# A transformer block with a ternary feed-forward on eight cores: weight codes one slot later, in rings of their own, and another order of down products

**Profile.** One profiled execution on the slowest core, in us unless ns is written; L12 is line 12 of the kernel. 1 busy time (PEld: TensorE's weight loads), 2 busy tenths in 40 slices (PEclk: granted clock), 3 DMA queues, 4 the chain that ended last, 5 costly groups with the idle time before them and its releaser, 6 DMA issues.

```text
span 2246.1 us, 36712 instructions; the slowest of 8 cores (2209.0 to 2246.1 us)
## 1 busy us (share of the span) xinstructions
PE 2061.1 (92%) x12537; PEld 1048.2 (47%) x12537; DVE 1289.7 (57%) x2135; ACT 974.8 (43%) x1249; POOL 219.9 (10%) x380
## 2 busy tenths in 40 slices
PE   2999999899989999899899999989998999899986
PEld 1545455454545545455544444444444444444442
DVE  3747676554544445453257886565755675665734
ACT  3633333346655656565523433352243234332511
POOL 0000000000010000000100111111111111111110
PEclk9999999999999999999999999999999999999998
DMA  8658878957679677995534546425842584347334
GB/s 191 189 123 266 244 228 236 244 154 204 197 201 228 199 206 196 231 244 152 170 106 148 168 142 202 141 95 182 281 141 89 177 279 131 113 169 271 104 125 157
DMA packets 126915, 411.36 MB, mean 183 GB/s; under 512 B 11632, under 2 KB 40336, under 8 KB 120464
## 3 DMA queue, kind: packets, MB, share of 16 engines
q1 hardware_dynamic: 75264, 213.93, 30.7%
q0 software_dynamic: 51472, 195.08, 30.5%
HBM read 379.60 MB, written 62.91 MB: 197 GB/s over the span
## 4 chain that ended last, share of the span: by engine, by line
PE 71%; DMA 15%; DVE 5%; issue 4%; ACT 3%; DVEq 2%; ACTq 0%; POOL 0%; SPq 0%; POOLq 0%
PE psA L1690 19%; PE psB L1378 15%; PE psB L1690 13%; PE psA L1604 6%; DMA t_sp<-tq 5%; DMA wbuf<-wffl 5%; PE psB L1387 5%; PE psB L1470 3%; PE psA L1451 3%; PE psB L1604 3%; DMA wst_u<-t_sp 2%; PE psT L1587 1%; DMA wv<-wvl 1%; ACT pt L1222 1%; DVE wst_c L827 1%
## 5 line engine op out<-in xcount | busy, mean ns | idle before, releaser
L1222 ACT ACTIVATE pt<-psA,negC 128x1024 bf16<-128x1024 f32 (+1 forms) x320 | 310.6, 978 | 212.5 <-PE psA L1451 135.5
L1387 PE MATMUL psB<-wv,y_fm 128*128 128x512 bf16 x1024 | 248.5, 390 | 23.0 <-ACT y_fm L1197 13.9
L1690 PE MATMUL psA<-wst_u,q1a 128*128 128x512 fp8e4 x1152 | 261.8, 379 | 4.7 <-ACT sn L1345 2.8
L1470 PE MATMUL psB<-vg,pt 128*128 128x129 bf16 x2176 | 182.0, 224 | 68.5 <-ACT pt L1222 47.1
L1378 PE MATMUL psB<-y_fm,wk 128*128 128x512 bf16 x1024 | 240.7, 383 | 3.1 <-DVE nrm L789 2.2
L1378 PE MATMUL psB<-y_fm,wq 128*128 128x512 bf16 x1024 | 241.9, 384 | 0.6 <-DVE dg L806 0.6
L1470 PEld LDWEIGHTS psB<-vg,pt 128*128 128x128 bf16 x2176 | 150.6, 100 | 153.3 <-issue 92.1
L673 POOL DMA_DIRECT2D wst_u<-t_sp x224 | 130.1, 583 | 718.2 <-PE psA L1690 696.0
L1451 PE MATMUL psA<-qh,kh 128*128 128x512 bf16 (+3 forms) x640 | 182.3, 355 | 0.0
L827 DVE TENSOR_REDUCE wst_c<-wbuf 128x1 f32<-128x1024 f32 x128 | 151.5, 1213 | 48.6 <-DMA wbuf<-wffl 48.2
L1690 PEld LDWEIGHTS psA<-wst_u,q1a 128*128 128x128 f16 x1152 | 112.0, 98 | 141.5 <-issue 7.8
(11 more groups left out here) (162 smaller groups left out, 2625.8 us busy)
## 6 DMA issues: line engine op xcount, KB each, us to landing
wbuf<-wffl SPq DMA_DIRECT2D x256, 512.0 KB, 5.9
wst_u<-t_sp POOLq DMA_DIRECT2D x224, 512.0 KB, 4.6
t_sp<-tq SPq DMA_DIRECT2D x32, 896.0 KB, 8.5
xt<-x SPq DMA_DIRECT2D x16, 1024.0 KB, 7.6
xr<-x POOLq DMA_DIRECT2D x16, 1024.0 KB, 7.1
out<-hb SPq DMA_DIRECT2D x16, 1024.0 KB, 7.5
wv<-wvl POOLq DMA_DIRECT2D x16, 512.0 KB, 15.9
wk<-wkl POOLq DMA_DIRECT2D x16, 512.0 KB, 9.3
```

The source lines that it names most:

```text
L1222: e.activation(out=p_t[g % 3][:, 0:w], in_=S2[g % 2][:, 0:w], func=ACT.Exp, bias=negC[:, hd:hd + 1], scale=1.0).then_inc(exp_done, 1)
L1387: mm = e.matmul(bank, y1_fm[:, c * S + t * 128:c * S + (t + 1) * 128], wv[:, c * 512:(c + 1) * 512], start=(c == 0), stop=(c == DC - 1))
L1470: mm = e.matmul(o_view(k)[:, s % 2, :], p_t[g % 3][:, off + s * 128 - q0:off + (s + 1) * 128 - q0], v_heads(hd // 4, kt)[:, hd % 4, 0:129] ...
L1690: mm = e.matmul(bank, lhs[:, (8 * s + c) * 128:(8 * s + c + 1) * 128], wst[:, (i % NSL) * SLW + c * 512:(i % NSL) * SLW + (c + 1) * 512], ...
```

**Old kernel.**

- time, median of 3 runs: 2246.88 us (2242.95 to 2248.57)
- profiled execution, its own time: 2247.62 us
- its span on the slowest core (core 5): 2246.1 us
- spans of all cores: 2209.0 to 2246.1 us
- TensorE matmul busy: 2061.1 us (92%)
- VectorE, ScalarE, GpSimd busy: 1289.7, 974.8, 219.9 us
- mean granted TensorE clock, core 5: 0.974
- DMA: 411.36 MB, mean 183 GB/s

**Task.**

```python
def _layernorm(x, axis=-1, eps=1e-5): ...
def _act_quant(x, bits=8):
    qb = float(2 ** (bits - 1) - 1)
    scale = qb / jnp.clip(jnp.max(jnp.abs(x), axis=-1, keepdims=True), EPS, None)
    return jnp.clip(jnp.round(x * scale), -qb, qb) / scale
def _weight_quant(w):
    s = jnp.clip(jnp.mean(jnp.abs(w)), EPS, None)
    return jnp.clip(jnp.round(w / s), -1.0, 1.0) * s
def _bitlinear(x, w, bits=8):
    return jnp.einsum('bsi,oi->bso', _act_quant(x, bits), _weight_quant(w))

x = L0_attn_X                                   # (8, 2048, 2048) float32
# causal attention, 16 heads of 128, projections Wq, Wk, Wv, Wo with biases
x = x + _layernorm(attn(_layernorm(x)))
h = _bitlinear(_layernorm(x), w_up)             # w_up (4096, 2048)
h = jnp.square(jax.nn.relu(h))
x = x + _layernorm(_bitlinear(h, w_down))       # w_down (2048, 4096)
```

**Patch.** Codes are made one slot after the clip, and the sums two slots after the slot of a group's last clip. The one ring tq becomes two, cb for codes and tb for sums, and the one store of 896 KB in a group becomes one of the three code slices, sent when the group is coded, and one of the four sums. The unit buffers go from four to five. The value weights of the next four heads are loaded in four pieces at slots 0, 3, 5 and 8 of a head instead of all at slot 0. In the first half of the down products (m = 4) the products (2,1) and (4,1) move one place ahead, the turns of the tiles that they need move with them, and two of these tiles are copied out by VectorE alone.

```diff
-      + [(4, k, p) for k, p in ((1, 0), (2, 0), (4, 0), (1, 1), (6, 0), (5, 0), (2, 1), (7, 0), (4, 1),
+      + [(4, k, p) for k, p in ((1, 0), (2, 0), (4, 0), (1, 1), (6, 0), (2, 1), (5, 0), (4, 1), (7, 0),
                                 (6, 1), (5, 1), (3, 0))]
...
-Q2_STAGE_AT = {(51, 0): 0, (53, 1): 1, (54, 0): 2, (55, 1): 3, (55, 3): 4, (57, 2): 5, (59, 1): 6, (60, 1): 7}
-Q2_TR_AT = {(54, 1): 0, (56, 0): 1, (56, 1): 2, (57, 1): 3, (58, 0): 4, (60, 1): 5, (61, 1): 6, (62, 1): 7}
-Q2_DVE_AT = {(53, 0): 0, (55, 0): 1, (55, 2): 2, (56, 0): 3, (57, 1): 4, (60, 1): 5, (61, 1): 6, (62, 1): 7}
-Q2_ACT_AT = {(53, 0): 0, (55, 0): 1, (55, 2): 2, (55, 4): 3, (57, 0): 4, (60, 0): 5, (61, 0): 6, (62, 0): 7}
-Q2_CORR_AT = {(56, 1): 0, (61, 2): 1}
-Q2_SUM_AT = {(56, 2): (0, True), (58, 2): (0, False), (62, 2): (1, True), (62, 3): (1, False)}
+Q2_STAGE_AT = {(51, 0): 0, (53, 1): 1, (54, 0): 2, (55, 1): 3, (55, 3): 4, (57, 2): 5, (59, 1): 6, (60, 0): 7}
+Q2_TR_AT = {(54, 1): 0, (56, 0): 1, (56, 1): 2, (57, 1): 3, (58, 0): 4, (60, 0): 5, (61, 1): 6, (62, 0): 7}
+Q2_DVE_AT = {(53, 0): 0, (55, 0): 1, (55, 2): 2, (56, 0): 3, (57, 1): 4, (59, 2): 5, (60, 1): 6, (61, 1): 7}
+Q2_ACT_AT = {(53, 0): 0, (55, 0): 1, (55, 2): 2, (57, 0): 4, (60, 1): 6, (62, 0): 7}
+Q2_BOTH = (3, 5)
+Q2_CORR_AT = {(56, 1): 0, (60, 2): 1}
+Q2_SUM_AT = {(56, 2): (0, True), (58, 2): (0, False), (61, 2): (1, True), (61, 3): (1, False)}
...
+NWB = 5
...
+WV_AT = (0, 3, 5, 8)
...
+def groups_at(j):
+
+    return [u // 4 for u in quant_range(j) if u % 4 == 3]
...
-    wbuf = [at(f"wbuf{i}", 184320 + 4096 * i, WU) for i in range(4)]
-    tq = at("tq", 147456, 16 * WU, U8)
-    tq16 = tq[:].bitcast(U16)
+    wbuf = [at(f"wbuf{i}", 184320 + 4096 * i, WU) for i in range(NWB)]
+    cb = at("cb", 147456, 8 * WU, U8)
+    tb = at("tb", 155648, 8 * WU, U8)
+    cb16 = cb[:].bitcast(U16)
+    tb16 = tb[:].bitcast(U16)
...
+        def unit_load(v):
+
+            g, k = divmod(v % NWU, 4)
             c = (g % 4) * WU
...
+            if NWB <= v < NWU + NWB:
+                e.wait_ge(wstat_red, v - NWB + 1)
+            elif v >= NWU + NWB:
+                e.wait_ge(qz_done, v - NWU - NWB + 1)
+            e.dma_start(out=wbuf[v % NWB][:], in_=wffl[4 * (g // 4) + k, :, c:c + WU]).then_inc(wu_ld[v % NWB], 16)
+
+        def b_store(g):
+            e.wait_ge(qz_done, 4 * g + 4)
+            c = (g % 4) * WU
+            b = (g % 2) * 4 * WU
+            e.dma_start(out=t_sp[g // 4, 0:3, :, c:c + WU].rearrange("o p f -> p o f"),
+                        in_=cb[:, b + WU:b + 4 * WU].rearrange("p (o f) -> p o f", f=WU)
+                        ).then_inc(b_spilled[g % 2], 16)
 
         def t_store(g):
             e.wait_ge(tt_done, g + 1)
             c = (g % 4) * WU
-            b = (g % 2) * 8 * WU
-            e.dma_start(out=t_sp[g // 4, :, :, c:c + WU].rearrange("o p f -> p o f"),
-                        in_=tq[:, b + WU:b + 8 * WU].rearrange("p (o f) -> p o f", f=WU)
+            b = (g % 2) * 4 * WU
+            e.dma_start(out=t_sp[g // 4, 3:7, :, c:c + WU].rearrange("o p f -> p o f"),
+                        in_=tb[:, b:b + 4 * WU].rearrange("p (o f) -> p o f", f=WU)
                         ).then_inc(t_spilled[g % 2], 16)
 
+        for v in range(NWU + NWB):
+            unit_load(v)
         for u in range(NWU):
-            e.wait_ge(qz_done, u + 1)
-            if u + 4 < NWU:
-                unit_load(u + 4, u % 4)
+            if u + NWB < NWU:
+                unit_load(NWU + NWB + u)
+            if u % 4 == 3:
+                b_store(u // 4)
             if u % 4 == 1 and u >= 4:
                 t_store(u // 4 - 1)
...
-                    if hd % 4 == 0 and hd // 4 < 3:
-                        wv_load(hd // 4 + 1)
...
+                if hd % 4 == 0 and hd // 4 < 3 and i in WV_AT:
+                    k = WV_AT.index(i)
+                    if k == 0:
+                        e.wait_ge(v_mm, NT * (hd // 4 + 1))
+                    else:
+                        e.wait_ge(s_mm, g + 1)
+                    wv_piece(hd // 4 + 1, k)
+                    if k == 3:
+                        bv_load(hd // 4 + 1)
...
             e.wait_ge(qz_done, 4 * g + 4)
+            if g >= 2:
+                e.wait_ge(t_spilled[g % 2], 16 * (g // 2))
...
-                for u in quant_range(g - 1):
-                    if u % 4 == 3:
-                        quant_sums(u // 4)
                 for u in quant_range(g):
                     quant_unit(u)
+                for k in groups_at(g - 2):
+                    quant_sums(k)
...
-        def tr_out(item, dst):
-            e.wait_ge(tr_mm, 2 * item + 1)
-            e.tensor_copy(out=dst.rearrange("p (c s) -> p c s", s=128), in_=TRB[6]).then_inc(tr_evac0, 1)
+        def tr_out(item, dst, k=0):
+            e.wait_ge(tr_mm, 2 * item + k + 1)
+            e.tensor_copy(out=dst.rearrange("p (c s) -> p c s", s=128),
+                          in_=TRB[6 + k]).then_inc((tr_evac0, tr_evac1)[k], 1)
...
                         tr_out(12 * b + 4 + j, q2_dst(j, 0))
+                        if j in Q2_BOTH:
+                            tr_out(12 * b + 4 + j, q2_dst(j, 1), 1)
...
             if u % 4 == 0 and g >= 2:
-                e.wait_ge(t_spilled[g % 2], 16 * (g // 2))
+                e.wait_ge(b_spilled[g % 2], 16 * (g // 2))
+                e.wait_ge(tt_done, g - 1)
             e.wait_ge(clip_done, u + 1)
-            c = (g % 2) * 8 * WU + (u % 4) * WU
-            e.activation(out=tq[:, c:c + WU], in_=wbuf[u % 4][:], func=ACT.Identity, bias=ones_f[:, 0:1],
+            c = (g % 2) * 4 * WU + (u % 4) * WU
+            e.activation(out=cb[:, c:c + WU], in_=wbuf[(NWU + u) % NWB][:], func=ACT.Identity, bias=ones_f[:, 0:1],
                          scale=(ninv_w if u % 4 < 2 else inv_w)[:, k:k + 1]).then_inc(qz_done, 1)
...
+                for u in quant_range(g - 1):
+                    code_unit(u)
...
-                for u in quant_range(g):
-                    code_unit(u)
```

More of the change, by code:

```diff
@@ L378, in build_core @@
     o_spilled = [sem(f"o_spilled{i}") for i in range(4)]
-    wu_ld = [sem(f"wu_ld{i}") for i in range(4)]
+    wu_ld = [sem(f"wu_ld{i}") for i in range(NWB)]
     wstat_red = sem("wstat_red")
@@ L388, in build_core @@
     tt_done = sem("tt_done")
+    b_spilled = [sem(f"b_spilled{i}") for i in range(2)]
     t_spilled = [sem(f"t_spilled{i}") for i in range(2)]
@@ L534, in sync_prog @@
         e.wait_ge(ln1_applied, NT)
-        def unit_load(u, ring):
-            g, k = divmod(u, 4)
+        def unit_load(v):
+            g, k = divmod(v % NWU, 4)
             c = (g % 4) * WU
[L539 to L547, removed]
+            if NWB <= v < NWU + NWB:
[10 more added lines that the diff above has]
+                        ).then_inc(b_spilled[g % 2], 16)
         def t_store(g):
@@ L603, in gpsimd_prog, with wv_piece, bv_load @@
     def gpsimd_prog(e):
[L604 to L609, removed]
+        def wv_piece(g, k):
+            e.dma_start(out=wv[:, k * 2048:(k + 1) * 2048],
+                        in_=wvl[g, :, k * 2048:(k + 1) * 2048]).then_inc(wv_ld[k], 16)
+        def bv_load(g):
             if g >= 1:
@@ L648, in quant_spilled @@
             for k in range(2):
+                e.wait_ge(b_spilled[k], 16 * (NWU // 8))
                 e.wait_ge(t_spilled[k], 16 * (NWU // 8))
@@ L678, in gpsimd_prog @@
                allow_small_or_imprecise_dtypes=True).then_inc(iota_done, 1)
-        wv_load(0)
+        for k in range(4):
+            wv_piece(0, k)
+        bv_load(0)
         e.wait_ge(x_ld[2], 16)
@@ L825, in stat_unit @@
         def stat_unit(u):
-            e.wait_ge(wu_ld[u % 4], 16 * (u // 4 + 1))
-            e.tensor_reduce(out=wst_c[:, u:u + 1], in_=wbuf[u % 4][:], axis=AX, op=ALU.add,
+            e.wait_ge(wu_ld[u % NWB], 16 * (u // NWB + 1))
+            e.tensor_reduce(out=wst_c[:, u:u + 1], in_=wbuf[u % NWB][:], axis=AX, op=ALU.add,
                             apply_absolute_value=True).then_inc(wstat_red, 1)
@@ L831, in quant_unit @@
             k = u // (NWU // 2)
-            e.wait_ge(wu_ld[u % 4], 16 * (NWU // 4 + u // 4 + 1))
-            e.tensor_scalar(out=wbuf[u % 4][:], in0=wbuf[u % 4][:], scalar1=lo_w[:, k:k + 1], scalar2=hi_w[:, k:k + 1],
+            v = NWU + u
+            e.wait_ge(wu_ld[v % NWB], 16 * (v // NWB + 1))
+            e.tensor_scalar(out=wbuf[v % NWB][:], in0=wbuf[v % NWB][:], scalar1=lo_w[:, k:k + 1], scalar2=hi_w[:, k:k + 1],
                             op0=ALU.max, op1=ALU.min).then_inc(clip_done, 1)
@@ L838, in quant_sums @@
             HW = WU // 2
[L839 to L842, removed]
+            b = (g % 2) * 4 * HW
+            n12 = cb16[:, b:b + HW]
+            n21 = cb16[:, b + HW:b + 2 * HW]
+            b11 = cb16[:, b + 2 * HW:b + 3 * HW]
             e.wait_ge(qz_done, 4 * g + 4)
-            e.tensor_tensor(out=tq16[:, b + 4 * HW:b + 6 * HW].rearrange("p (o f) -> p o f", f=HW),
```

(9 more changed lines are left out.)

**Effect.** Faster: a run takes 3.5% less time than it did.

| | before | after |
|---|---|---|
| time, median of 10 runs | 2244.05 us | 2170.35 us |
| ratio of the times, 95% interval | | 0.9651 (0.9636 to 0.9667) |
| profiled execution, its own time | 2247.62 us | 2165.48 us |
| spans of all cores | 2209.0 to 2246.1 us | 2135.3 to 2163.9 us |
| mean of the eight spans | 2228.7 us | 2150.5 us |

In some executions the cores of one die ran at a lower granted clock (2264 to 2450 us for the kernel after); the median counts them and the ratio leaves them out. The ratio makes 78 us less (0.0349 x 2244), as the spans do (2228.7 - 2150.5 = 78.2). The forecast was 2203 us, between 2184 and 2228: the direction was right, the gain forecast (44 us) far too small.

The account below looks back on a forecast made before the run. TensorE was taken to bound the kernel almost everywhere. Gains of 25 + 5 + 18 = 48 us led from 2246.9 to about 2199 us, taken as 2203 for crowded transfers, between 2184 and 2228.

Parts of the forecast that it names:

- 25 us for the codes: Attention, while weights are quantized: later coding and separate rings return about 25 of TensorE's 35.6 us wait for probabilities.
- 18 for the down order: Down products: two products between slot release and use remove nearly all of TensorE's 22.6 us weight-slice waits, 18 us.
- 5 for the buffer: Attention: a fifth unit buffer gives late loads more room, returning 5 of TensorE's 21.3 us wait for output banks.
- 4 taken off for crowded transfers: Attention: transfers already crowd and a faster TensorE crowds them more, so 2203 us was taken instead of about 2199.
- the turned tiles, wanted earlier in the new order, fit in: Down products: the new order wants a turned tile earlier; its two VectorE copies fit into half a product.
- The value weights in pieces: Attention: pieces spread their load, 15.9 us a piece, and free the stores beside it; nothing counted for it.
- The slower case: Attention: last value piece about 10 us late in three heads, down gain 18, giving 2259 us; chance of slower 0.06.

**Why the gain was so much larger than forecast.**

The main cause of the 78 us: most of TensorE's waits for the probabilities and for the weight slices are gone (in the mean of the cores 34.7 us in the stretch of the codes and 20.1 us in the feed-forward before, 1.5 us and none after), and with them the lower clock behind such waits. In the stretch where the weight codes are made, the later coding and the separate rings together took 37.4 us (527.9 to 490.4 us, mean of the cores); with only these two undone the stretch took 527.8 us again. The new order of the down products took 26.7 us of the feed-forward (882.0 to 855.3 us); with it alone undone the stage took 880.2 us. The fifth unit buffer took most of the 12.2 us ahead of the first code; with four buffers 10.5 us of them were back. The rest is within 3 us.

The forecast was right in direction and in the places. Its sum (25 us for the codes, 18 for the down order, 5 for the buffer, 4 taken off for crowded transfers: 44 us) fell 34 us short. The step that failed is the price of a wait: each was counted at its own length at most, and the slower clock behind it not at all. That clock is 22 of the 34 us. Of the rest some 4 us are the buffer, 4 the amount taken off, 2.4 the codes and 0.9 the down order. Term by term:

- **The codes, forecast 25 us of a wait of 35.6: measured 37.4.** Of this 27.4 us are less idle time, close to the 25, and 10.0 us came from the clock. That the 25 came so close is luck: no row stood behind taking two thirds of the wait. Nearly all of it went (34.7 to 1.5 us in the mean of the cores), and new waits that the forecast did not have took some 6 us of that back, above all those for VectorE's tile dg with the maxima of the norms (4.4 us).
- **The clock was no term of the sum.** TensorE's busy time for the same matmuls fell by 22 of the 78 us: 10.0 us in the codes, 7.8 in the feed-forward, 3.2 ahead of the codes, 1.6 behind them. It came back with the waits: with the later coding and the rings undone TensorE was busy 484.9 us in the codes (475.3 in the kernel after, 485.3 before), with the down order undone 825.8 us in the feed-forward (818.5 and 826.3). A wait does not cost its own length alone. Here is the kernel before around one of them: TensorE's matmuls in order of time (start us, us, engine, line), and then stretches of the same time (busy us of each engine, the granted clock third from the end):

```profile
529.17 1.89 PE L1387 MATMUL psB<-wv,y_fm 128*128 128x512 bf16 x8
533.94 0.56 PE L1470 MATMUL psB<-vg,pt 128*128 128x129 bf16 x7 [2.88 <-ACT pt L1222]
...
535.10 3.39 PE L1387 MATMUL psB<-wv,y_fm 128*128 128x512 bf16 x8
...
538.78 1.89 PE L1378 MATMUL psB<-y_fm,wk 128*128 128x512 bf16 x8
```

```profile
529.00:531.00 2.00, 2.00 (x13) 0.85 (x10) 1.43 (x3) 0.00 (x0) 0.00 (x0) 1.00 1.09 416
531.00:534.00 3.00, 0.12 (x3) 0.09 (x3) 0.81 (x1) 2.34 (x3) 0.00 (x0) 1.00 0.66 217
534.00:538.00 4.00, 4.00 (x18) 1.80 (x19) 0.59 (x2) 3.67 (x8) 0.00 (x0) 0.59 0.71 159
538.00:542.00 4.00, 4.00 (x30) 2.23 (x29) 2.51 (x6) 2.64 (x4) 0.78 (x1) 0.98 0.95 335
```

  Eight matmuls take 1.89 us, then TensorE waits 2.88 us, and the next eight of the same form take 3.39 us at a granted clock of 0.59, before it is back at 0.98. The wait of 2.88 us cost 1.50 us more in these eight matmuls alone. The Trainium skill, "TensorE: Matmul & The Clock Gate", Part 1 on the clock gate, says that the array runs at 1.2 GHz by default and that activity releases it to 2.4 GHz. The trace agrees, with eight matmuls in 1.89 us at a clock of 1.00 and in 3.39 us behind the wait.
- **The down order, forecast 18 us: measured 26.7, and 24.9 when it was undone alone.** The step itself was right: of the slices T1 and T3, sums of weight codes, T1 was wanted one product after its ring slot came free and T3 at once, and in the new order two products lie between in both cases. The waits fell from 20.1 us to nothing in the mean of the cores; 18.9 us less idle time was left, close to the 18 us, and the clock gave the other 7.8 us. Before the change a wait and its cost stand in two lines of TensorE's timeline:

```profile
1714.38 1.06 PE L1587 MATMUL psT<-ident,sg 128*128 128x128 bf16 x16
1720.11 6.49 PE L1690 MATMUL psB<-wst_u,q2a 128*128 128x512 fp8e4 x16 [4.67 <-DMA wst_u<-t_sp]
1726.43 3.62 PE L1690 MATMUL psA<-wst_u,q2a 128*128 128x512 fp8e4 x16
```

  Sixteen matmuls took 6.49 us behind the wait of 4.67 us and 3.62 us once the clock was back: the wait cost 4.67 + 2.87 us. The forecast also had it that the turned tiles, wanted earlier in the new order, fit in; the waits for them grew from 7.3 to 8.4 us, and with the old order and places back they were 7.3 us.
- **The fifth buffer, forecast 5 us: measured 10.5 to 12.2.** In the mean of the cores VectorE's waits for units ahead of the first code fell from 49.1 to 24.8 us (37.8 us with four buffers again) and TensorE's wait for the output banks there from 16.7 to 9.9 us (15.4 with four buffers). The stretch lost 9.0 us of idle time, and the clock gave the other 3.2 us.
- **The 4 us taken off for crowded transfers did not show.** The DMA share in the codes rose from 0.79 to 0.84 of the engines' time, yet VectorE's wait for units there did not grow in the mean of the cores (22.7 us before, 20.3 after). On the slowest core it did, from 24.3 to 38.0 us, and even there TensorE waited only 1.2 us for the probabilities: with the codes one slot behind, a late unit does not stop the exponential at once.
- **The value weights in pieces were counted at nothing, and that held.** Sent at once again they cost 5 +/- 8 us. The slower case, a last piece landing too late, did not occur: no wait of TensorE on them is in the trace of the kernel after.

Which of the two stops in front of the codes was the dearer cannot be answered by a share for each, since they overlap: with the codes back in the slot of their clip, but in separate rings, the stretch lost 11.6 us; with one ring and one store, but the codes a slot later, 10.2 us; with both, 37.4 us. In both single cases ScalarE still stood long (126.1 us before clips; 46.3 us before stores, on the slowest core), but TensorE waited only 15.8 and 12.7 us for the probabilities, against 35.0 us with both, and its clock stayed at 0.990 and 0.988, against 0.972. ScalarE's spare time, which is its waits for scores that TensorE has not made yet, goes with this. These are its waits before the exponential in the stretch of the codes, on the slowest core, in the kernel before, the kernel after, with the codes in the slot of their clip, with one ring and one store, and with both:

```profile
ACT pt L1222 <- PE psA L1451: 10.0, 11, 2.2
ACT pt L1255 <- PE psA L1485: 72.2, 70, 2.3
ACT pt L1255 <- PE psA L1485: 11.4, 13, 2.3
ACT pt L1239 <- PE psA L1468: 59.3, 64, 2.0
ACT pt L1239 <- PE psA L1468: 12.5, 14, 2.2
```

With the second line of the scores the mean of the cores is 14, 102, 11, 82 and 15 us, in the same order. With the clip in the way alone, ScalarE stands before clips for the most part in time in which it would have stood for scores, and nearly all of that time is used up (102 to 11 us); with the stops before stores added hardly any was left to take them, and TensorE waited.

**What to carry to other kernels.**

Price a wait of the engine that sets the time at its length and the slower clock behind it: here 57 us of waits taken away brought 22 us more. Where a helper engine stops for two reasons in one slot, undo them together before calling either one small: apart they were worth 11.6 and 10.2 us, together 37.4. And a slice wanted right after its ring slot comes free is one that the order of its users can serve: two products moved one place ahead, with the turns of their tiles, took away all eight waits.

**What the runs showed of the hardware.**

A longer wait shows the lower clock level in full. Stretches of the kernel before around the longest wait of TensorE for the probabilities (9.22 us, ended at 951.5 us), columns as above:

```profile
942.00:946.00 4.00, 0.30 (x2) 0.00 (x0) 0.33 (x1) 0.00 (x0) 0.00 (x0) 0.79 1.07 269
946.00:950.00 4.00, 0.00 (x0) 0.00 (x0) 0.00 (x0) 0.86 (x1) 0.00 (x0) 0.50 0.72 151
950.00:954.00 4.00, 2.48 (x29) 2.02 (x30) 1.49 (x4) 4.00 (x5) 0.00 (x0) 0.50 0.48 144
954.00:958.00 4.00, 4.00 (x16) 1.76 (x15) 0.41 (x1) 2.21 (x3) 0.00 (x0) 0.50 0.81 271
958.00:962.00 4.00, 4.00 (x31) 2.22 (x29) 2.30 (x5) 1.71 (x2) 0.00 (x0) 1.00 0.77 221
```

TensorE did nothing from 942.3 to 951.5 us; the clock fell to 0.50 during the wait, the lower of its two levels (1.2 of 2.4 GHz), and was still there until 958 us, with TensorE busy again. The store that ScalarE stood for there (12.5 us, the longest of them) thus cost TensorE the wait and some 6.5 us at half the clock. Not every wait did so, and its length alone does not tell: in the down products of the kernel before, one of 2.30 us was followed by sixteen matmuls in 3.61 us, at full speed, and one of 2.02 us by sixteen in 5.30 us.
